# Pairing the guests of a PSUM ring: two chunks' transposes, then two chunks' mix, and an exponential in two halves

## The edit

Odd chunks mix two chunks into one slot, even chunks transpose two chunks into one slot (with a slot more for the last field's, once in four chunks). ScalarE and VectorE take both chunks of a pair in one instruction each. The exponential becomes two instructions with a sum each, the second after the evictions of step 0; `fold` adds the sums. In the opening other slots are used, and TensorE's waits for them stand at the first step's waves. The last ten mixes go in five pairs.

```diff
-MIXES_AFTER = {(1, 0, 3): 1, (2, 0, 0): 1,
-               (2, 1, 0): 2, (2, 1, 1): 2, (1, 2, 3): 1, (3, 1, 0): 1, (2, 2, 0): 2}
+MIXES_AFTER = {(2, 0, 0): 1, (2, 1, 0): 1, (2, 1, 1): 1, (3, 1, 0): 1, (2, 2, 0): 1}
...
+def guests_of(n):
+    return 2 if (n + TURN_AHEAD) % (CHUNKS // 2) == 0 else 1
...
+def wave_slot(n, j, w):
+    return (R * WAVES * n + WAVES * j + w + guests_before(n + 1 if j >= GUESTS_AT else n)) % RING
...
-            def exp(t):
-                positive(act, folded_ready, t)
-                act.wait_ge(max_ready, t + 1)
-                act.activation(skew_write[:, 1:SHIFTS + 1, :].rearrange("p (h s) i -> p h s i", h=2),
-                               scores[:, :, 0:HALF].rearrange("p h (s i) -> p h s i", i=F), ACT.Exp,
-                               bias=neg_max[:, 0:1], accum_out=row_sum[:, 0:1]).then_inc(exp_ready, 1)
+            def exp(t, h):
+                if h == 0:
+                    positive(act, folded_ready, t)
+                    act.wait_ge(max_ready, t + 1)
+                half = SHIFTS // 2
+                act.activation(skew_write[:, 1 + half * h:1 + half * (h + 1), :],
+                               scores[:, h, 0:HALF].rearrange("p (s i) -> p s i", i=F), ACT.Exp,
+                               bias=neg_max[:, 0:1], accum_out=row_sum[:, h:h + 1]).then_inc(exp_ready, 1)
...
+            def chunk(n):
+                for j in range(R):
+                    if j == GUESTS_AT and n % 2 == 1 and n >= MIX_AT:
+                        copy_mix(n - MIX_AT, guest_slot(n, 0))
+                    if j == GUESTS_AT and n % 2 == 0:
+                        v = n + TURN_AHEAD
+                        if v < ALL_CHUNKS:
...
+                            keep_turned(v, 2, guest_slot(n, 0))
+                    if n % CHUNKS == 1 and n > 1 and j < 2:
+                        exp(n // CHUNKS - 1, j)
+                    relu(R * n + j, n, n % 2, j)
...
-                dve.wait_ge(exp_ready, t + 1)
-                dve.reciprocal(inv_sum[:], row_sum[:]).then_inc(fold_step, 1)
+                dve.wait_ge(exp_ready, 2 * t + 2)
+                dve.tensor_tensor(all_sum[:], row_sum[:, 0:1], row_sum[:, 1:2], ALU.add).then_inc(fold_step, 1)
+                dve.wait_ge(fold_step, 4 * t + 1)
+                dve.reciprocal(inv_sum[:], all_sum[:]).then_inc(fold_step, 1)
...
-                        if mixes and j == 3:
+                        if mixes and k == 1 and j == 3:
...
+            def guests(n):
+                u, v = n - MIX_AT, n + TURN_AHEAD
+                if n % 2 and u >= 0:
+                    evicted(R * n + GUESTS_AT - 1, WAVES - RING)
+                    for each in range(u, u + 2):
+                        mix(each, (raw, 2 * guest_slot(n, 0)))
+                if n % 2 == 0 and v < ALL_CHUNKS:
+                    evicted(R * n + GUESTS_AT - 1, WAVES - RING + guests_of(n) - 1)
+                    turn(v, 0, guest_slot(n, 0), guest_slot(n, 1))
+                    turn(v + 1, 1, guest_slot(n, 0))
...
-            turn(1, SPARE_SLOT)
+            pe.wait_ge(kept, 1)
+            turn(1, 0, 1)
             pe.wait_ge(wt_in, 16)
             pe.wait_ge(onehot_made, ONEHOTS)
-            pe.wait_ge(l1_kept, BLOCKS * L1)
-            pe.wait_ge(kept, TURN_AHEAD)
```

More of the change, by code:

```diff
@@ L73 @@
 GUESTS_AT = R // 2
[L74 to L77, removed]
 H1, H2 = 512, 256
@@ L82 @@
 LAST_ROWS = TILE // 2
-LAST_COL = R * FM
+MIX_PAIRS = MIX_BEHIND // 2
+MIX_AT = MIX_BEHIND + 1
 IDS = ALL_CHUNKS * R
@@ L103, with guests_before, guest_slot @@
 TOWER = tower_order()
-MIXES_AFTER = {(1, 0, 3): 1, (2, 0, 0): 1,
-               (2, 1, 0): 2, (2, 1, 1): 2, (1, 2, 3): 1, (3, 1, 0): 1, (2, 2, 0): 2}
-assert sum(MIXES_AFTER.values()) == MIX_BEHIND
+MIXES_AFTER = {(2, 0, 0): 1, (2, 1, 0): 1, (2, 1, 1): 1, (3, 1, 0): 1, (2, 2, 0): 1}
+assert sum(MIXES_AFTER.values()) == MIX_PAIRS
 def late_mixes(n):
[L113 to L120, removed]
+    first = ALL_CHUNKS // 2 - MIX_PAIRS + sum(MIXES_AFTER.get(bank, 0) for bank in TOWER[:n])
+    return range(2 * first, 2 * (first + MIXES_AFTER.get(TOWER[n], 0)), 2)
+def guests_of(n):
+    return 2 if (n + TURN_AHEAD) % (CHUNKS // 2) == 0 else 1
+def guests_before(n):
+    return sum(guests_of(m) for m in range(n))
+def guest_slot(n, i):
+    return (R * WAVES * n + GUESTS_AT * WAVES + guests_before(n) + i) % RING
+def wave_slot(n, j, w):
+    return (R * WAVES * n + WAVES * j + w + guests_before(n + 1 if j >= GUESTS_AT else n)) % RING
 def high_slot(k, j):
@@ L193, in build @@
         neg_max = sb("neg_max", [P, 1])
-        row_sum = sb("row_sum", [P, 1])
+        row_sum = sb("row_sum", [P, 2])
+        all_sum = sb("all_sum", [P, 1])
         inv_sum = sb("inv_sum", [P, 1])
@@ L200, in build @@
         w_rows = sb("w_rows", [P, 2, R * CHUNKS, ROWS])
-        mixed = [sb(f"mixed{i}", [P, Q, R, FM]) for i in range(2)]
+        mixed = sb("mixed", [P, Q, 2 * R, FM])
         ao = sb("ao", [P, B])
@@ L244, in build @@
         last_loaded = sem("last_loaded")
+        last_kept = sem("last_kept")
         x_stored = [sem(f"x_stored{i}") for i in range(TURNS_HELD)]
@@ L273, in by_row, with by_pair @@
         def by_row(banks, first):
-            return banks[:, first:first + 2, :].rearrange("p h (a x) -> p (h a) x", a=PER_ROWS)[:, :, 0:R * FM]
-        def by_pair(banks, bank, r):
-            return banks[:, bank, :].rearrange("p (a x) -> p a x", a=PER_ROWS)[:, :, FM * r:FM * (r + 1)]
+            return banks[:, first:first + 2, :].rearrange("p h (a x) -> p (h a) x", a=PER_ROWS)
+        def by_pair(banks, bank, k, r):
+            return banks[:, bank, :].rearrange("p (a x) -> p a x", a=PER_ROWS)[:, :, FM * (R * k + r):FM * (R * k + r + 1)]
         def late_home(u):
-            return (scores, 0) if u % 2 else (raw, 4)
+            return (scores, 0) if u // 2 % 2 else (raw, 4)
         skew_write = skewed[:, 0:F * (FX + 1)].rearrange("p (i w) -> p w i", w=FX + 1)
@@ L412, in relu @@
                 for w in range(WAVES):
-                    pair, half, at_ring = w // HALVES, w % HALVES, 2 * wave_slot(j, w)
+                    pair, half, at_ring = w // HALVES, w % HALVES, 2 * wave_slot(n, j, w)
                     at = bass.ds(PAIRED * s + pair, 1)
@@ L443, in chunk_of_xt @@
[L443 to L450, removed]
-                act.wait_ge(turned, v + 1)
[L452 to L457, removed]
-                act.activation(at[:, :, :, F:FX], fields[:, :, :, 0:SHIFTS], ACT.Copy)
-                act.activation(at[:, :, :, 0:FM], fields, ACT.Copy).then_inc(kept, 1)
@@ L461, in two_chunks @@
[L461 to L482, removed]
+            def copy_mix(u, slot):
+                act.wait_ge(ao_ready, u + 2)
+                act.wait_ge(mix_ready, u + 4)
+                act.activation(mixed[:].rearrange("p q m f -> p q (m f)"), by_row(raw, 2 * slot), ACT.Copy
+                               ).then_inc(mix_copied, 2)
@@ new lines, in exp, with keep_last @@
+            def exp(t, h):
[6 more added lines that the diff above has]
+                               bias=neg_max[:, 0:1], accum_out=row_sum[:, h:h + 1]).then_inc(exp_ready, 1)
+            def keep_last(v, slot):
+                parity, half = v // CHUNKS % 2, last_half(v)
+                positive(act, mix_scaled, v - 2 * CHUNKS + CHUNKS // 2)
+                act.wait_ge(turned, v + 1)
+                act.activation(xt[:, parity, LAST_ROWS * half:LAST_ROWS * (half + 1), FM],
+                               raw[:, 2 * slot + half, 0:LAST_ROWS], ACT.Copy).then_inc(last_kept, 1)
@@ new lines, in keep_turned @@
+            def keep_turned(v, count, slot):
+                positive(act, mix_scaled, v + count - 2 * CHUNKS)
+                act.wait_ge(turned, v + count)
+                c = v % CHUNKS
+                at = xt[:, v // CHUNKS % 2, Q * R * c:Q * R * (c + count)].rearrange("p (m q) f -> p q m f", q=Q)
+                fields = by_row(raw, 2 * slot)[:, :, 0:R * FM * count].rearrange("p q (m f) -> p q m f", f=FM)
+                act.activation(at[:, :, :, F:FX], fields[:, :, :, 0:SHIFTS], ACT.Copy)
+                act.activation(at[:, :, :, 0:FM], fields, ACT.Copy).then_inc(kept, count)
@@ new lines, in chunk @@
+            def chunk(n):
[5 more added lines that the diff above has]
+                        if v < ALL_CHUNKS:
+                            if v == CHUNKS:
+                                act.wait_ge(l1_stored, 16)
+                            if last_half(v) is not None:
+                                keep_last(v, guest_slot(n, 1))
+                            keep_turned(v, 2, guest_slot(n, 0))
+                    if n % CHUNKS == 1 and n > 1 and j < 2:
+                        exp(n // CHUNKS - 1, j)
+                    relu(R * n + j, n, n % 2, j)
@@ L484, in _ @@
             act.wait_ge(small_in, 16)
-            act.activation(row_sum[:], bias[:, 0:1], ACT.Exp)
+            act.activation(row_sum[:], bias[:, 0:2], ACT.Exp)
             for n in range(BLOCKS * L1):
```

(132 more changed lines are left out.)

## The program it belongs to

```python
inner = x[:, row] * x[:, col]          # x: 2048 samples x 33 fields x 128, 528 pairs of fields
fm = relu(einsum('bpd,ad->bpa', inner, attn_W) + attn_b)
scores = einsum('ba,bpa->bp', gnn_feature, fm)
attn = softmax(scores, axis=1)
attn_output = einsum('bp,bpd->bd', attn, inner) * 100.0
z = concatenate([gnn_feature, attn_output], axis=1)
h = concatenate([z, r_gnn_feature], axis=1)
h = relu(h @ W_top1 + b_top1)
h = relu(h @ W_top2 + b_top2)
y = h @ W_top3
```

## Baseline

| what | value |
|---|---|
| median of 3 runs | 2289.33 us (2287.84 to 2290.02) |
| the profiled execution: time, span | 2288.81 us, 2287.0 us |
| busy: PE, DVE, ACT, POOL | 99%, 93%, 75%, 39% |
| L725 PE matmuls | 32768, 1849.5 us busy |
| L725 stretch between two scores | 14.42 us; 14.67 us in one beside an exponential |
| L559 DVE multiply | 512, mean 2352 ns |
| L577 DVE add of halves | 1024, mean 763 ns |
| L616 and L620 DVE, finishing one mix | mean 685 and 689 ns |
| L439 ACT exponential at 1001.70, reading its sum | 1.24 us, 0.22 us |
| opening: transposes of chunk 2; last gather of chunk 3 | at 33.51 us; from 35.01, 1.05 us long |
| granted TensorE clock | 1.0 of full speed |

### Profiler output for the unedited kernel

One profiled execution on the slowest core, in us unless ns is written; L12 is line 12 of the kernel. 1 busy time (PEld: TensorE's weight loads), 2 busy tenths in 40 slices (PEclk: granted clock), 3 DMA queues, 4 the chain that ended last, 5 costly groups with the idle time before them and its releaser, 6 DMA issues.

```text
span 2287.0 us, 98458 instructions
## 1 busy us (share of the span) xinstructions
PE 2267.7 (99%) x42208; PEld 1326.9 (58%) x42208; DVE 2136.2 (93%) x2048; ACT 1719.7 (75%) x2532; POOL 893.8 (39%) x536
## 2 busy tenths in 40 slices
PE   8999999999999999999999999999999999999998
PEld 4555555555555555555555555555555555565554
DVE  6999999999999999999999999999999999999984
ACT  6777777777777777777777777777777777777772
POOL 8844453353434334344343333335334333444000
PEclk9999999999999999999999999999999999999999
DMA  5112121131222112121121212212122122212113
GB/s 173 55 41 61 44 74 48 44 75 47 63 55 64 47 56 66 44 72 50 44 70 51 64 46 63 57 45 75 46 63 58 45 63 56 65 45 57 40 35 93
DMA packets 125762, 134.88 MB, mean 59 GB/s; under 512 B 79744, under 2 KB 80400, under 8 KB 124688
## 3 DMA queue, kind: packets, MB, share of 16 engines
q1 hardware_dynamic: 108432, 93.96, 14.8%
q0 software_dynamic: 16896, 34.64, 6.1%
HBM read 83.44 MB, written 45.10 MB: 56 GB/s over the span
## 4 chain that ended last, share of the span: by engine, by line
PE 99%; ACT 0%; DMA 0%; issue 0%; DVE 0%; SPq 0%
PE raw L725 80%; PE scores L737 11%; PE raw L703 3%; PE raw L685 2%; PE raw L798 1%; PE raw L768 1%; PE raw L794 1%; DMA high<-in_gnn_t 0%; PE scores L703 0%; ACT high L423 0%; DVE products L661 0%; PE raw L690 0%; ACT products L503 0%; PE raw L805 0%; DVE high L577 0%
## 5 line engine op out<-in xcount | busy, mean ns | idle before, releaser
L725 PE MATMUL raw<-products,attn_wt 128*32 128x264 f32 x32768 | 1849.5, 386 | 3.3 <-ACT xt L459 1.5
L725 PEld LDWEIGHTS raw<-products,attn_wt 128*32 128x32 f32 x32768 | 1066.8, 110 | 762.0 <-ACT low L423 7.6
L373 POOL DMA_INDIRECT x_turn<-in_tables,ids_sb x512 | 868.6, 1696 | 1133.8 <-PE raw L685 846.1
L559 DVE TENSOR_TENSOR products<-xt 128x2112 f32 (+1 forms) x512 | 1204.0, 2352 | 13.0 <-PE raw L725 6.7
L423 ACT ACTIVATE high<-raw,g_shift,g_size 128x528 f32<-128x528 f32 x1024 | 811.7, 793 | 263.1 <-PE raw L725 238.0
L423 ACT ACTIVATE low<-raw,small_sb 128x528 f32<-128x528 f32 x1024 | 719.1, 702 | 247.3 <-PE raw L725 234.5
L577 DVE SCALAR_TENSOR_TENSOR high<-low,g_low,high 128x528 f32<-128x528 f32 x1024 | 746.5, 763 | 70.0 <-ACT high L423 64.9
L737 PE MATMUL scores<-high,sign_col 128*32 128x264 f32 x4096 | 254.4, 389 | 1.8 <-DVE high L577 1.8
L737 PEld LDWEIGHTS scores<-high,sign_col 128*32 128x32 f32 x4096 | 120.2, 109 | 81.8 <-issue 2.3
L620 DVE TENSOR_REDUCE ao<-mixed 128x512 f32 (+1 forms) x128 | 88.1, 689 | 20.2 <-DVE mixed L616 13.0
L703 PEld LDWEIGHTS raw<-w_rows,x_mix 64*64 64x64 f32 x3936 | 68.6, 134 | 53.9 <-ACT low L423 42.9
(11 more groups left out here) (49 smaller groups left out, 206.2 us busy)
## 6 DMA issues: line engine op xcount, KB each, us to landing
x_scratch<-x_turn SPq DMA_DIRECT2D x128, 256.0 KB
x_mix<-x_scratch SPq DMA_DIRECT2D x128, 256.0 KB
x_turn<-in_tables,ids_sb POOLq DMA_INDIRECT x512
weights_scratch<-folded SPq DMA_DIRECT2D x16, 512.0 KB
w_rows<-weights_scratch SPq DMA_DIRECT2D x64, 128.0 KB
layer_scratch<-xt SPq DMA_DIRECT2D x1, 3072.0 KB, 14.7
high<-layer_scratch SPq DMA_DIRECT2D x2, 1024.0 KB, 6.7
high<-in_gnn_t SPq DMA_DIRECT2D x4, 256.0 KB, 5.3
```

What stands on the lines that cost most here:

```text
L373: return pool.indirect_dma_start(out, None, table, bass.IndirectOffsetOnAxis(ap=ids_sb[:, at:at + 1], axis=0))
L559: dve.tensor_tensor(products[parity][:].rearrange("p (q s i) -> p q s i", q=Q, i=F), left, right, ALU.mult).then_inc(products_ready, 1)
L725: last = pe.matmul(raw[UNITS * q:UNITS * (q + 1), at_ring + c, 0:HALF], attn_wt[:, UNITS * w:UNITS * (w + 1)], products[j][:, at:at + HALF ...
```

## On the chip

Run time went up by 1.7%.

The changed kernel took 2327.06 us (2325.43 to 2328.32) against 2289.07 us before (four runs of each): ratio 1.0167, 95% interval 1.0154 to 1.018.

| stretch | before | after | difference |
|---|---|---|---|
| start to the second score block | 66.02 | 74.48 | +8.5 |
| second score block to that of the last chunk | 2159.45 | 2188.90 | +29.4 |
| from there to the end | 61.5 | 63.1 | +1.6 |

The account below looks back on a forecast made before the run. The prediction took TensorE, 99% busy, to bound the kernel: 2289.3 - 8 (pairs) - 4 (shorter exponential) + 2 (opening) + 41 (waits for VectorE) = 2320 us, range 2290 to 2334.

Parts of the forecast that it names:

- the exponential's second half: Behind step 0's four evictions, the last ending at 1005.61; VectorE, needing both halves, starts folding near 1006.5 instead of 1002.98.
- the doubled mix: In the chunk of the late fold, VectorE finishes two mixes instead of one: about 1.1 us more.
- the slack: Next chunk's first multiply ended at 1015.80, TensorE needs it near 1018.1: 2.3 us against 4.8 us of delay.
- the later fold: VectorE's folding beside the exponential starts 3.5 us later, plus 0.2 us for the added sum.
- what a wait costs: TensorE waits 2.5 us for VectorE's multiply and some 0.4 us at the next step: 41 us over 14 tiles.
- the pairs: Paired mixes and transposes shorten TensorE's stream by 0.14 us per pair of chunks, 8 us over 59 pairs.
- the shorter exponential: Two halves give back most of the 0.25 us longer stretch beside an exponential, some 4 us over the tiles.
- The opening's cost: Chunk 3 is transposed at about 34 us while its gather issues until 36.06: about 2 us net cost.

## Looking back

### Why the kernel became slower, and where the prediction missed

**Main cause, as predicted: the exponential's second half makes VectorE late.** The prediction was that this half stands behind the four evictions of a tile's first step in that chunk, that VectorE waits for it at the old place of the fold, and that the delay with the doubled mix is more than the slack before TensorE needs the next chunk's first product. The trace shows 3.26 us of idle time on VectorE before the fold, and TensorE waiting 1.96 us for that multiply. With the fold alone moved one step later, and nothing taken out, the kernel took 2276.13 us instead of 2327.06 us, so the order on VectorE is worth 51 us, more than the whole loss of 38 us. With the exponential put back whole it took 2277.30 us.

**Both parts of the delay were needed for its size.** The prediction added 3.7 us for the later fold and 1.1 us for the doubled mix against 2.3 us of slack. Measured from the start of TensorE's second half of the chunk, the fold began 3.1 us later than before, the added sum took 0.2 us and the doubled mix 1.0 us, so the multiply ended 4.35 us later; 2.4 us of it were slack. With the exponential whole and the mixes doubled TensorE never waited for the multiply; with only the exponential halved, in the kernel before, the time was 2309.84 us, 21 us over the 2288.70 us beside it. That is the behaviour of delays that eat up one common slack: the smaller one is free alone, and costs its full size once the larger has used the slack up.

**The term that was too small: what a wait costs.** The prediction took 2.5 us and 0.4 us of waiting, 41 us over 14 tiles, and nothing for a slower clock behind the wait. The wait itself was about that (1.96 and 0.19 us, 2.6 us more between scores, in the three tiles that show it alone). But in 11 of the 14 tiles the granted clock fell to 0.50 soon after the wait, 1.2 instead of 2.4 GHz, and was back 3.5 to 4.5 us after TensorE went on. Those tiles lose 3.9 us instead of 2.6 us, about 14 us in sum, and the term came to 51 instead of 41 us. Why the clock fell in 11 tiles and not in the other three stays open: a wait of 1.96 to 2.00 us came before in all of them. Behind the waits of 0.93 to 1.10 us of the kernel with only the exponential halved, it stayed at 1.00 in all 14 tiles. The Trainium skill (TensorE: Matmul & The Clock Gate, "What's actually happening") tells of two states of the clock, with idle time leading to the lower one. The 0.50 and 1.00 of these stretches agree with two states, and idle time came before each 0.50; in the three tiles it did not lead to it.

**The gains were underrated.** The prediction set 8 us for the pairs and 4 us for the shorter exponential. Where nothing waits (the fold moved), the stretch from the second score block to the last chunk's is 2137.2 us against 2159.4 us before: 22 us. With the exponential whole and the pairs kept it is 2139.1 us, so some 20 us of this come with the pairs and 2 us with the halves. A pair of chunks takes 34.05 us instead of 34.35 us, 0.30 us and not 0.14 us. About half of it lies in the mixes: two take 1.09 us to the scores, where two single ones took 0.63 us each to the transposes, 0.17 us saved and not 0.1 us. The rest lies in the transposes, of which the prediction expected only a little: two blocks take 0.64 us, where two single ones took 0.39 us each. The Trainium skill (TensorEngine Tiling (Array Packing), "Key Properties") says that a change of tiling mode drains TensorE. Mixes on 64x64 tiles and transposes on 64x128 tiles no longer follow each other, and the shorter blocks agree with it, but no run here measures a drain by itself. The halves are worth less than thought: the chunk beside the exponential has 17.38 us between scores with it whole and 17.25 us with it halved and the fold moved, 0.13 us a tile.

**The opening's cost was underrated too.** The prediction gave it 2 us; the second score block came 8.5 us later. It took the gather for chunk 3 to be issued by 36 us, as in the trace of before, and left out the time from issue to landing: the last of these gathers was issued at 38.09 us, and the transposes began at 40.63 us after a wait of 7.58 us. The issue was later than before because two gathers ahead of it held GpSimd for 3.00 and 3.66 us instead of 1.41 and 1.97 us; what made them longer stays open. The clock was at 0.50 behind the wait, and the next 256 matmuls took 2.1 us longer than elsewhere. This wait is there with the fold moved and with the exponential whole as well (7.5 and 7.6 us), so the gain of these two kernels is net of it.

The errors partly cancel, which is luck: the wait and the opening were 16 us too small (51 and 8.5 us instead of 41 and 2), the gains 10 us too small (22 instead of 12), and the end of the kernel took 1.6 us more. Hence 2327 us instead of 2320 us.

### What to carry to other kernels

Before an instruction is split or moved on one engine, look for who waits for its last part, and at what place of its own order: where that engine runs in program order, a wait there holds back all that stands behind it, and moving the consumer can be worth more than the split (here one line, 51 us). Add up the delays that lie in one stretch before comparing them with the slack, as one that is free alone may cost its full size beside another. And price a wait of the bounding matmul engine by the stretch after it as well, with its granted clock.

### What the runs showed of the hardware

A wait of 1.96 to 2.00 us, in a kernel that keeps TensorE busy 98% of the time, was followed by a granted clock of 0.50 in 11 tiles of 14, with 1.3 us lost on top of the wait. In these 11 the clock was still at 1.00 in the wait and fell 0.1 to 1.1 us after TensorE had gone on; in the other three tiles, with the same wait, it stayed at 1.00. Finishing two mixes in one instruction each takes VectorE 1.22 and 1.22 us, against 0.69 and 0.69 us for one mix, so a pair is 0.3 us cheaper than two.
